# A graph attention and expert kernel on Trainium2: the ring of expert weights is placed 16 words further in SBUF

## The chip, the cores and the metric

The kernel runs on one core of one Trainium2 chip. The metric is the device time of the whole program in microseconds (us), the median of several runs. It computes in float32, apart from counts, one-hots and masks.

## What is computed

A node table x of 1250 x 768 goes through two graph attention layers (8 heads of 96, then 1 head of 768, over 40,000 edges) and then through a soft mixture of 64 experts with 16 slots each. The part that matters here is the mixture:

```python
phi_n = phi * rsqrt(sum(phi ** 2, axis=0) + 1e-6)
logits = einsum('bmd,npd->bmnp', x, phi_n)          # 1250 nodes x 1024 slots
D = softmax(logits, axis=1)                          # dispatch, over the nodes
C = softmax(logits.reshape(b, m, n * p), axis=-1)    # combine, over the slots
Xs = einsum('bmd,bmnp->bnpd', x, D)
hdn = layernorm(Xs) * ln_g + ln_b
hdn = gelu(einsum('bnpd,ndh->bnph', hdn, w1) + b1)   # w1: 64 x 768 x 1536
Ys = einsum('bnph,nhd->bnpd', hdn, w2) + b2          # w2: 64 x 1536 x 768
Y = einsum('bsd,bms->bmd', Ys, C)
```

Each expert has two weight matrices of 4.7 MB, used once, for 16 slots: 604 MB for 64 experts.

## The kernel before

All of SBUF that the kernel uses is one tensor, `arena`, of 53,200 four-byte words in each of 128 partitions. The helper `at(off, ...)` gives a view of it that begins at word `off`, so the place of every buffer is a number written out by hand. In the built program the arena itself begins 16,512 bytes into each partition; 16,512 is 129 x 128, so it is a multiple of 128 and not of 256.

The program has three stages. First the features, the edge counts and the two attention layers. Their buffers stand at their own offsets: `W1A` for weights that arrive in pieces of 1536 bytes per partition (line 359), `AVEC`, `X` and others. Then the logits: x is normalised, transposed (`XC`, `XCT`), multiplied with the transposed slot vectors `PHT` (line 1517), and the result is kept whole in `L`, 10 tiles of 125 nodes x 1024 slots. Then the experts, in 8 groups of 8 (`ST = 8`, `GE = 8`).

The expert weights come through a ring `RG` of 3 slots (`RING`), each of 4 x 1536 words per partition (`RW = QUAD * HID`, 24,576 bytes, a multiple of 256). A piece `n` fills one slot: `fetch(n)` on the SyncE queue waits until TensorE has used piece n - 3 (`w_used`), and then issues two DMAs (line 460). Each DMA brings, to each of the 128 partitions, two contiguous rows of 1536 words (6144 bytes), one for each of two experts. A group has 24 pieces: 12 of w1 (`up`, line 1622) and 12 of w2 (`down`, line 1654). There are 192 pieces and 384 such DMAs. TensorE waits for a piece with `landed(n)`. The first three pieces are fetched as soon as the second attention layer has released the memory (`o2_psum`), while the logits are still computed; the others follow one by one as slots come free. Beside each piece TensorE works for other groups (`beside`: dispatch sums on line 1545, transposes, output parts on line 1582). At the end the last group's output parts are added to x by VectorE (line 1259), and the result is stored.

The offsets stand in this order, and each follows from the one before: `L_OFF`, then `L` (10,240 words), the ring, `PHT`, `XG`, `YS`, `CMB`, `GT`, `BT`, `FB1T`, and the working area `FW` with `XC`, `XCT`, `XGS`, `HTS`, `HS`, `HB`, `DC`, `B2G`, `ONES`. `SM` is a separate area behind it for small things, the identity matrix `IDENT` among them; an assertion keeps the two apart.

Of the kernel before, what the change touches and what calls it, by code (L numbers as in the profile page):

```python
# [93 lines left out]
def gnn_ffn(nc, x, src, dst, W1, a_src1, a_dst1, b1, W2, a_src2, a_dst2, b2,  # L94
            phi, ln_g, ln_b, w1, fb1, w2, fb2, out):
    with ExitStack() as ctx:
# [7 lines left out]
        def at(off, *shape, parts=128, dtype=F32):  # L104

            n = 1
            for s in shape:
                n *= s
            size = 2 if dtype in (BF16, F16, U16) else 4
            words = (n * size + 3) // 4  # L110
            assert off + words <= WORDS, (off, words)
            v = arena[0:parts, off:off + words]
            if dtype != F32:
                v = v.bitcast(dtype)
            v = v[:, 0:n]
            if len(shape) == 2:
                v = v.rearrange("p (a b) -> p a b", b=shape[1])
            elif len(shape) == 3:
                v = v.rearrange("p (a b c) -> p a b c", b=shape[1], c=shape[2])
            elif len(shape) == 4:  # L120
                v = v.rearrange("p (a b c d) -> p a b c d", b=shape[1], c=shape[2], d=shape[3])
            return v
# [27 lines left out]
        WK = G_OFF + 4704  # L150
# [6 lines left out]
        ADB2 = at(WK + 3754, NODES)  # L157
        RB2 = at(WK + HSP * 8, NODES)
        ALDR = at(4000, NODES, parts=HEADS)
        SM = WK + 8583  # L160
        IDENT = at(SM, 128)
        ALDC = at(SM + 128, NT, HEADS, parts=NP)
        ALSC = at(SM + 208, NT, HEADS, parts=NP)
        ALSU = at(SM + 288, NT, HEADS, parts=NP)
        ALSL = at(SM + 368, NT, HEADS, parts=NP)
        MCOL = at(SM + 448, HT, parts=NP)
        TCOL = at(SM + 454, HT, parts=NP)
# [55 lines left out]


        X2 = at(0, NT, D + 1, parts=NP)
        L_OFF = 7696
        L = at(L_OFF, NT, SLOTS, parts=NP)
        RG_OFF = L_OFF + NT * SLOTS
        RG = [at(RG_OFF + RW * s, QUAD, HID) for s in range(RING)]
        PHT_OFF = RG_OFF + RING * RW  # L230
        PHT = at(PHT_OFF, KD, SLOTS)
# [120 lines left out]
        def _(sp):  # L352
# [93 lines left out]
            def fetch(n):  # L446
# [7 lines left out]
                for q in range(0, QUAD, 2):  # L454
# [3 lines left out]
                    else:  # L458
                        rows = w2[bass.ds(e, 2, step=SUB), 256 * k:256 * k + 256, :].rearrange("q (p j) d -> p q (j d)", j=2)
                    sp.dma_start(RG[slot][:, q:q + 2, :], rows).then_inc(w_in[slot], 16)  # L460

# [832 lines left out]
        def _(pe):  # L1294
# [309 lines left out]
            def up(g):  # L1604
# [11 lines left out]
                for u in range(USES):  # L1616
# [3 lines left out]
                    for j in range(HID // 512):  # L1620
                        for q in range(QUAD):
                            last = m.matmul(ps[32 * q:32 * q + 32, j, :], XGS[:, k, q, PSLOT * b:PSLOT * b + 32],  # L1622
                                            RG[slot][:, q, 512 * j:512 * j + 512], start=(u == 0), stop=(u == USES - 1), skip_group_check=True)
                    last.then_inc(w_used, 1)
# [12 lines left out]
            def down(g):  # L1637
# [9 lines left out]
                for u in range(USES):  # L1647
# [3 lines left out]
                    for j in range(2):  # L1651
                        for f in range(2):
                            for q in range(QUAD):
                                last = m.matmul(ps[32 * q:32 * q + 32, 3 + f, 0:HALF], HTS[:, 2 * k + j, q, PSLOT * b:PSLOT * b + 32],  # L1654
                                                RG[slot][:, q, D * j + HALF * f:D * j + HALF * f + HALF],
                                                start=False, stop=(u == USES - 1 and j == 1), skip_group_check=True)
# [37 lines left out]
```

## Time and profile before

| | us |
|---|---|
| median of 3 runs | 2508.22 |
| lowest, highest | 2506.24, 2515.97 |
| the profiled execution | 2502.64 |
| its span, from the first to the last instruction | 2500.9 |

| engine | busy us | share of the span |
|---|---|---|
| TensorE, matmul | 1773.5 | 71% |
| TensorE, weight load | 776.5 | 31% |
| VectorE | 831.1 | 33% |
| ScalarE | 480.9 | 19% |
| GpSimd | 348.3 | 14% |
| DMA queue of SyncE, share of the 16 DMA engines | | 65.1% |

The shares are means over stages that have different limits, so they have to be read by stretch. The profile cuts the span into 40 slices of 62.5 us: the attention layers fill the first 14, the logits the 14th to the 17th, the experts the rest.

### The profile page before, as it was taken

The page shows a single profiled execution, that of the slowest core. Times are in us where ns is not written, and L with a number is a line of the kernel's source. Part 1 is how long each engine was busy: PE and PEld are TensorE (multiplying, and loading weights), DVE is VectorE, ACT ScalarE, POOL GpSimd, SP SyncE. Part 2 cuts the span into 40 slices and gives each one's busy share as a digit, 9 for nine tenths or more (in the row PEclk, how much of TensorE's full clock was granted, in tenths as well). Part 3 has the DMA queues.
Part 4 walks back from the last instruction along what each step waited for, and adds up shares of the span by engine and source line. Part 5 has one row for each costly group of instructions (what it writes and reads, how often), then busy time and mean ns, then how long its engine had stood idle before and what let it go on. Part 6 is the DMA issues. An engine that isn't in the chain of part 4 may idle for free.

```text
span 2500.9 us, 22864 instructions
## 1 busy us (share of the span) xinstructions
PE 1773.5 (71%) x8951; PEld 776.5 (31%) x8951; DVE 831.1 (33%) x1378; ACT 480.9 (19%) x687; POOL 348.3 (14%) x272
## 2 busy tenths in 40 slices
PE   0799377778999888767666676667676676665666
PEld 0455234345656444322122122122122122121222
DVE  4898899995323311210110110111111111100102
ACT  0011577887322021110010010010010010000000
POOL 4000677776240000000000000000000000000000
PEclk9999697889999999888888889888988888887878
DMA  5000111111050300399999999999999999999998
GB/s 117 1 0 20 62 53 56 56 55 47 31 125 1 151 0 0 147 416 416 417 416 416 417 411 417 417 412 417 417 404 417 416 416 417 416 410 417 417 413 312
DMA packets 133968, 647.98 MB, mean 259 GB/s; under 512 B 19142, under 2 KB 22214, under 8 KB 133873
## 3 DMA queue, kind: packets, MB, share of 16 engines
q1 hardware_dynamic: 133873, 646.65, 65.1%
q8 instruction: 67, 1.10, 0.2%
q14 instruction: 28, 0.23, 0.0%
HBM read 638.80 MB, written 3.98 MB: 257 GB/s over the span
## 4 chain that ended last, share of the span: by engine, by line
DMA 45%; PE 28%; DVE 6%; ACT 5%; issue 3%; SPq 1%; POOL 0%; DVEq 0%; ACTq 0%
DMA arena<-in_L_ffn_w_dram 44%; PE ps L1654 6%; PE ps L1467 5%; PE ps L1622 5%; PE ps L1517 4%; PE ps L1431 2%; ACT ps L638 1%; PE ps L1380 1%; DVE arena L1028 1%; DVE ps L987 1%; ACT arena L629 1%; SPq L460 1%; PE ps L1545 1%; PE ps L1582 1%; DMA arena<-row_dram 1%
## 5 line engine op out<-in xcount | busy, mean ns | idle before, releaser
L1622 PE MATMUL ps<-arena 128*32 128x512 f32 x2304 | 339.7, 734 | 253.7 <-DMA arena<-in_L_ffn_w_dram 251.6
L1654 PE MATMUL ps<-arena 128*32 128x384 f32 x3072 | 356.9, 621 | 199.7 <-DMA arena<-in_L_ffn_w_dram 199.7
L1259 DVE SCALAR_TENSOR_TENSOR arena<-ps,arena 125x384 f32<-125x384 f32 x160 | 98.8, 618 | 517.0 <-PE ps L1582 514.7
L1380 PE MATMUL ps<-arena 125*97 125x313 f32 x640 | 229.1, 504 | 52.6 <-DVE arena L1028 45.5
L1654 PEld LDWEIGHTS ps<-arena 128*32 128x32 f32 x3072 | 108.3, 133 | 432.5 <-DMA arena<-in_L_ffn_w_dram 250.8
L527 POOL TENSOR_TENSOR arena<-arena 125x626 f32<-125x626 f32 x160 | 221.8, 1409 | 45.7 <-ACT arena L629 37.6
L1622 PEld LDWEIGHTS ps<-arena 128*32 128x32 f32 x2304 | 76.6, 127 | 470.7 <-DMA arena<-in_L_ffn_w_dram 279.5
L569 POOL COPY arena<-arena 128x384 f32<-128x384 f32 x14 | 6.7, 508 | 1200.1 <-PE ps L1622 1069.9
L1204 DVE RECIPROCAL arena<-ps 128x1 f32<-128x1 f32 x8 | 1.3, 168 | 505.7 <-PE ps L1545 505.7
L1380 PEld LDWEIGHTS ps<-arena 125*97 125x97 f32 x640 | 113.1, 190 | 153.8 <-DVE arena L1028 65.6
L1028 DVE SCALAR_TENSOR_TENSOR arena<-ps,arena 125x626 f32<-125x626 f32 x160 | 127.9, 801 | 29.5 <-ACT ps L638 29.5
L638 ACT ACTIVATE ps<-arena 125x626 f32<-125x626 f32 x160 | 124.3, 777 | 53.6 <-DVE arena L1028 41.5
L1467 PE MATMUL ps<-arena 125*125 125x384 f32 (+1 forms) x400 | 130.4, 486 | 0.8 <-ACT arena L661 0.8
L1545 PE MATMUL ps<-arena 125*128 125x384 f32 (+1 forms) x320 | 126.9, 524 | 2.6 <-DVE arena L1186 2.6
L629 ACT ACTIVATE arena<-arena 125x626 f32<-125x626 f32 x160 | 128.3, 803 | 0.0
L1582 PE MATMUL ps<-arena 128*125 128x384 f32 x320 | 124.2, 515 | 1.1 <-issue 1.1
L780 ACT ACTIVATE arena<-arena 128x1 f32<-128x1 f32 x8 | 1.6, 203 | 577.6 <-DVE arena L1212 577.6
L1517 PE MATMUL ps<-arena 128*125 128x512 f32 x240 | 111.9, 625 | 0.0
L987 DVE SCALAR_TENSOR_TENSOR ps<-arena,ps 125x626 f32<-125x626 bf16 x128 | 111.0, 867 | 2.2
L1325 PE MATMUL ps<-arena 125*125 125x500 f16 x320 | 80.2, 400 | 23.1 <-DVE arena L916 23.1
L916 DVE TENSOR_SCALAR arena<-arena 125x500 f16<-125x500 f16 x320 | 86.8, 345 | 18.3 <-PE ps L1325 18.2
L1467 PEld LDWEIGHTS ps<-arena 125*125 125x125 f32 x400 | 74.3, 187 | 54.3 <-ACT arena L661 1.4
(205 smaller groups left out, 1535.2 us busy)
## 6 DMA issues: line engine op xcount, KB each, us to landing
arena<-in_L_ffn_w_dram SPq DMA_DIRECT2D x384, 1536.0 KB, 16.1
arena<-in_x_dram SPq DMA_DIRECT2D x2, 3360.0 KB
arena<-al_dram SPq DMA_DIRECT2D x16, 313.0 KB, 3.9
arena<-row_dram SPq DMA_DIRECT2D x16, 312.5 KB, 3.6
arena<-in_L_gnn_W_dram SPq DMA_DIRECT2D x12, 384.0 KB, 6.3
arena<-row_dram SPq DMA_DIRECT2D x16, 273.4 KB, 4.2
out_dram<-arena SPq DMA_DIRECT2D x5, 672.0 KB
arena<-in_L_ffn_phi_dram SPq DMA_DIRECT2D x1, 3072.0 KB, 29.2
```

The source lines that it names most:

```text
L527: g.tensor_tensor(RL[u % 4], RL[u % 4], R2B[b % 3][0:NP, :], ALU.add).then_inc(summed, 1)
L629: a.activation(RL[u % 4], ADB[b % 2][0:NP, :], ACT.Relu, scale=1 - SLOPE, bias=ALSU[:, k, h:h + 1]).then_inc(upper_ready, 1)
L638: a.activation(XB[u % 2], two(RL[u % 4]), ACT.Exp, bias=ALSL[:, k, h:h + 1]).then_inc(e_ready, 1)
L987: v.scalar_tensor_tensor(out=MAXB, in0=edges, scalar=al, in1=MAXB, op0=ALU.add, op1=ALU.max).then_inc(max_step, 1)
L1028: v.scalar_tensor_tensor(out=two(PR[u % 3]), in0=XB[u % 2], scalar=1.0, in1=two(CNT3[:, k, base:base + HSP]), op0=ALU.min, op1=ALU.mult).t ...
L1380: last = m.matmul(OUTB[:, f, :], H1[:, k, b % HEADS, :], PR[u % 3][:, HS2 * f:HS2 * f + HS2], start=(k == 0), stop=(k == NT - 1))
L1467: last = m.matmul(ps[0:NP, 4 + 2 * s + f, 0:HALF + f], P2[k][:, NP * i:NP * i + NP], H2[:, k, f * HALF:f * HALF + HALF + f], start=(k == 0 ...
L1517: last = m.matmul(ps[0:NP, 2 + 2 * (i % 2) + f, :], XCT[i % 2][:, k, :], PHT[:, k, 512 * f:512 * f + 512], start=(k == 0), stop=(k == KD - 1))
L1545: last = m.matmul(ps[:, b + f, 0:HALF + f], DC[:, k, :], X2[:, k, f * HALF:f * HALF + HALF + f], start=(k == 0), stop=(k == NT - 1))
L1582: m.matmul(ps[0:NP, 5 + q % NPB, 0:HALF], CTC[:, NP * i:NP * i + NP], YS[e % 4][:, f * HALF:f * HALF + HALF], start=True, stop=True).then_ ...
L1622: last = m.matmul(ps[32 * q:32 * q + 32, j, :], XGS[:, k, q, PSLOT * b:PSLOT * b + 32], RG[slot][:, q, 512 * j:512 * j + 512], start=(u == ...
L1654: last = m.matmul(ps[32 * q:32 * q + 32, 3 + f, 0:HALF], HTS[:, 2 * k + j, q, PSLOT * b:PSLOT * b + 32], RG[slot][:, q, D * j + HALF * f:D ...
```

## The change

```diff
@@ -157,7 +157,7 @@
         ADB2 = at(WK + 3754, NODES)
         RB2 = at(WK + HSP * 8, NODES)
         ALDR = at(4000, NODES, parts=HEADS)
-        SM = WK + 8583
+        SM = WK + 8599
         IDENT = at(SM, 128)
         ALDC = at(SM + 128, NT, HEADS, parts=NP)
         ALSC = at(SM + 208, NT, HEADS, parts=NP)
@@ -223,9 +223,10 @@
 
 
         X2 = at(0, NT, D + 1, parts=NP)
-        L_OFF = 7696
+        L_OFF = 7712
         L = at(L_OFF, NT, SLOTS, parts=NP)
         RG_OFF = L_OFF + NT * SLOTS
+        assert RG_OFF % 32 == 0
         RG = [at(RG_OFF + RW * s, QUAD, HID) for s in range(RING)]
         PHT_OFF = RG_OFF + RING * RW
         PHT = at(PHT_OFF, KD, SLOTS)
```

`L`, the ring and everything that follows from it begin 16 words, 64 bytes, further; so does `SM`, which makes the room. No instruction is added, removed, moved to another engine or given another wait, and no size changes: only addresses differ. The buffers of the attention layers stay where they were, except the small ones in `SM`.

For the ring: `RG_OFF` was 17,936 words, 71,744 bytes, which is 64 past a multiple of 128. It is now 17,952 words, 71,808 bytes, a multiple of 128. With the arena's own start the ring began 88,256 bytes into the partition, 192 past a multiple of 256; it now begins at 88,320, which is 345 x 256. Slots and rows are multiples of 256 bytes, so this holds for every row that the ring receives. The places in DRAM that the rows come from do not change.

## Rows read from the trace of the kernel before

**Rows 1.** The page, the span in 40 slices (legend in tenths; GB/s moved by DMA).
```profile
PE   0799377778999888767666676667676676665666
...
PEclk9999697889999999888888889888988888887878
DMA  5000111111050300399999999999999999999998
GB/s 117 1 0 20 62 53 56 56 55 47 31 125 1 151 0 0 147 416 416 417 416 416 417 411 417 417 412 417 417 404 417 416 416 417 416 410 417 417 413 312
```

**Rows 2.** Stretches of the expert stage; columns in the first line.
```profile
core 0: us, PE busy (x) PEld busy (x) DVE busy (x) ACT busy (x) POOL busy (x), PEclk, DMA share, GB/s
...
1040.00:1240.00 200.00, 137.00 (x868) 45.10 (x864) 19.27 (x26) 12.37 (x12) 0.96 (x2) 0.86 1.01 414
1240.00:1440.00 200.00, 132.04 (x861) 43.68 (x849) 19.26 (x26) 12.37 (x12) 0.96 (x2) 0.89 1.02 416
...
1840.00:2040.00 200.00, 134.55 (x868) 46.73 (x872) 32.95 (x47) 14.94 (x15) 1.92 (x4) 0.87 1.01 413
...
2240.00:2440.00 200.00, 124.65 (x820) 38.58 (x812) 16.38 (x23) 9.38 (x10) 0.00 (x0) 0.80 1.02 416
```

**Rows 3.** Who SyncE's queue waited for, 1050 to 2501 us (total, times, longest).
```profile
SPq L460 <- PE ps L1654: 623.6, 93, 14.7
SPq L460 <- PE ps L1622: 618.6, 93, 9.4
```

**Rows 4.** Groups by line, same stretch: busy, mean ns | idle before, releaser.
```profile
L1654 PE MATMUL ps<-arena 128*32 128x384 f32 x3072 | 356.9, 621 | 199.7 <-DMA arena<-in_L_ffn_w_dram 199.7
L1622 PE MATMUL ps<-arena 128*32 128x512 f32 x2232 | 328.7, 733 | 251.6 <-DMA arena<-in_L_ffn_w_dram 251.6
```

**Rows 5.** The page, DMA issues: count, KB each, median us to landing.
```profile
arena<-in_L_ffn_w_dram SPq DMA_DIRECT2D x384, 1536.0 KB, 16.1
```

**Rows 6.** The chain that ended last, its final pieces: start, us, what.
```profile
2460.91 17.64 DMA arena<-in_L_ffn_w_dram
2478.55 0.04 issue
2478.60 2.79 PE ps L1654 x32
2481.38 1.13 issue
2482.51 13.15 PE ps L1582 x40
2495.66 0.02 issue
2495.68 0.62 DVE arena L1259
```

**Rows 7.** Stretches with the first expert pieces after an idle time of the DMA.
```profile
853.00:857.00 4.00, 1.28 (x8) 1.05 (x9) 1.82 (x5) 1.06 (x3) 0.93 (x4) 0.79 1.02 422
...
1042.00:1046.00 4.00, 4.00 (x32) 1.35 (x28) 0.00 (x0) 0.00 (x0) 0.00 (x0) 1.00 1.02 423
1042.00:1048.00 6.00, 5.77 (x36) 2.03 (x32) 0.00 (x0) 0.00 (x0) 0.00 (x0) 1.00 1.01 421
```

**Rows 8.** Stretches in which rows of 32, 1536 and 3072 bytes arrive.
```profile
3.00:7.00 4.00, 0.00 (x0) 0.00 (x0) 0.00 (x0) 0.00 (x0) 4.00 (x1) 1.00 0.48 27
...
20.00:23.00 3.00, 0.00 (x0) 0.00 (x0) 0.00 (x0) 0.00 (x0) 0.00 (x0) 1.00 1.05 390
...
734.00:738.00 4.00, 4.00 (x14) 2.27 (x13) 2.42 (x5) 0.00 (x0) 4.00 (x3) 1.00 1.03 398
```

**Rows 9.** The stage of the logits: stretch 903 to 1040 us, without DMA.
```profile
903.00:1040.00 137.00, 113.65 (x347) 54.70 (x349) 34.93 (x49) 30.20 (x45) 1.10 (x2) 0.90 0.00 0
```

**Rows 10.** The chain, the same stage: start, us, what.
```profile
933.35 12.01 PE ps L1517 x24
946.43 1.23 DVE arena L1155
949.34 10.32 PE ps L1517 x24
```

**Rows 11.** The stretch of the expert stage in which the weights came slowest.
```profile
1850.00:1950.00 100.00, 66.19 (x478) 23.54 (x482) 15.28 (x23) 5.39 (x6) 0.00 (x0) 0.87 1.00 409
```

## The prediction

> **What bounds the kernel now.** I read the slices first, then the stretches of the last stage, then the waits, then the end of the chain. In the slices [rows 1] the DMA engines are nearly idle from the second to the 16th, start in the 17th, and from the 18th they are full: 22 slices at 9 tenths or more, at 404 to 417 GB/s, and a last one that the end cuts short. TensorE shows 6 or 7 tenths in the same slices, so it isn't what fills them. The stretches [rows 2] say it in numbers: the engines' packets take 1.01 or 1.02 times the whole time of all 16 DMA engines, the rate is 413 to 416 GB/s, and in 200 us TensorE is busy for 125 to 137. There is no gap that an earlier issue could fill; only the speed of a packet counts.
>
> The waits agree, if read with care. SyncE's queue waits 1242 us for TensorE [rows 3], which looks as if TensorE held the DMA back. But TensorE in turn sits idle for 200 us and 252 us before its two groups of expert matmuls, waiting for a landing [rows 4]. Both waits are the same loop, seen from both ends: a slot comes free, its refill queues behind the refills of the other slots, and lands a median 16.1 us later [rows 5]. Since the DMA engines never stop between, the loop runs at their pace. Its length fits: 378 DMAs of 1536 KB remain after the first six, 594.5 MB, which is 1429 us at 416 GB/s; the stretch from 1040 us to the last landing, 2460.91 + 17.64 = 2478.55 [rows 6], is 1438 us.
>
> So 1438 of the 2501 us are proportional to the time of a packet of 6144 bytes: 16 engines x 6144 bytes / 416 GB/s = 236.3 ns. One ns on it is 0.42%, or 6.1 us of the program. Behind the last landing come 2.79 + 1.13 + 13.15 us of TensorE work, VectorE and the store, the same as before whatever the ring does.
>
> **The change, part by part.** No instruction is added or removed and no wait is changed, so there are only four things to price.
>
> 1. *Rows of the ring begin elsewhere.* 98,304 rows of 6144 bytes used to begin 192 bytes past a multiple of 256 and now begin on one. The trace of before has no ring at another offset, so I bound the effect by its other rows. The first is a stretch with the same offset, but right after an idle time of the DMA: 422, 423 and 421 GB/s [rows 7], 16 x 6144 / 422 = 232.9 ns for a row. The old offset doesn't stand in the way of that rate; what makes 416 of it later is something else, which sets in as the 16 engines lose the common start. The second is the engines' time for other row lengths [rows 8], worked out as share x 16 x bytes / rate. Rows of 32 bytes (the edge lists): 0.48 x 16 x 32 / 27 = 9.1 ns. Rows of 1536 bytes (the first layer's weights, whose 12 places begin at 36, 68, 100 and so on past a multiple of 256, none on one, and none even on a multiple of 32): 1.05 x 16 x 1536 / 390 = 66.2 ns. The line through these two gives 9.1 + 6112 x 57.1 / 1504 = 241.2 ns for 6144 bytes, with about 2 ns of rounding; the ring takes 1.02 x 16 x 6144 / 416 = 241.0 ns. Three kinds of destination with three kinds of offset lie on one line of a fixed part and a part per byte. So the value I take is nothing. A gain is bounded by the 422 GB/s of the first pieces, as if the whole difference to 416 were the offset's: 1.4%, 1438 x (1 - 416 / 422) = 20.4 us. A loss is bounded by the slowest stretch, 409 GB/s [rows 11]: 1438 x (416 / 409 - 1) = 24.6 us. Neither reason nor row excludes either sign, but the line lies nearest to zero.
>
> One row speaks for an effect. Slot vectors in rows of 3072 bytes also begin 192 past a multiple of 256, and run at 398 GB/s, 123.5 ns a row. A line by rate alone through the 1536-byte rows (16 x 1536 / 390 = 63.0 ns) and the ring's first pieces (232.9 ns) gives 119.6 ns there and 236.3 - 232.9 = 3.4 ns less than the ring's steady value. Both are 3 to 4 ns above it, with the same offset. I take this as the late loss of the common start rather than as the offset, because the first pieces have that offset too and lie on the line; it is why the gain keeps a chance.
>
> The Trainium skill, page "DMA: Bandwidth & Descriptors", section "How a descriptor splits into AXI transactions", says that a transfer not starting on a multiple of 256 bytes has its first transaction begin at the boundary below, and pays beats of 32 bytes for the bytes before its start. By that rule a row of the ring had 6 unused beats and one transaction more than 24, and now has neither. By the page's own beat of 32 bytes at 850 MHz this would be an estimated 7 ns a row.
>
> 2. *TensorE reads the ring, `PHT`, `DC`, `XGS` and `HTS` 64 bytes further.* In the expert stage it is busy for 62 to 69% of a stretch [rows 2], so even 5% on every matmul (7 us in 200) stays under the DMA. In the stage of the logits it is on the chain, 12.01 or 10.32 us for each tile with 1.23 us of VectorE between [rows 10], and busy for 113.65 of 137 us [rows 9]. The same shape and engine take the same time from any tile in this trace, so I put it at zero; 1% would be 1.1 us there and 0.2 us in the tail [rows 6].
>
> 3. *ScalarE, VectorE and GpSimd read and write moved tiles.* On the chain is line 1155, 1.23 us for each of 10 tiles [rows 10]. The tiles were 4-byte words at a multiple of 64 bytes and still are: zero, or 1% of 12 us.
>
> 4. *`SM` moves.* It holds columns and the identity, whose content and size are the same: zero.
>
> The sum is 2502.64 + 0 = 2502.64 us on the profiled execution's own scale, its span of 2500.9 and 1.7 us around it. That execution lies 5.6 us under the median of the runs, 2508.22, which is one of three between 2506.24 and 2515.97. The new median is to be compared with the old one, so I predict 2508.0 us.
>
> **The rivals.**
>
> *Whole beats saved.* If each ring row now saves the six 32-byte beats below its start, the price by rows of this trace is 6 x 32 bytes x (232.9 - 63.0) / 4608 ns = 7.1 ns of 236.3, 3.0%, 1438 x 0.030 = 43 us: 2465 us. For it speaks the 3072-byte row above. Against it: the first pieces reach 422 GB/s with the old offset, and the line through rows of 32 and 1536 bytes leaves nothing for the ring to lose beyond 2 ns of rounding. TensorE would not take the place of the DMA, as it has a third of the stage free. This is what the rule of the Trainium skill on "DMA: Bandwidth & Descriptors" gives. Chance 4%.
>
> *A part of it.* The 3.4 ns between the first pieces and the steady stream come from rows that straddle a boundary, once the engines no longer run in step. Then the stream runs at 422 from end to end: 20 us less, 2488 us. Chance 9%.
>
> *Slower.* All rows of all 16 engines now begin on the same large boundary, and if this brings the engines' writes or reads into each other's way, the difference between the first pieces and the steady stream grows instead. The slowest stretch shows how far it can go, 409 GB/s, 24.6 us: 2533 us. It decides from a rate of 416 / (1 + 12.5 / 1438) = 412.4 GB/s. What speaks for it is only that the rate does fall from 422 to 416 as the transfers mix; against it, that the destinations of before also all had one and the same offset. Chance 7%.
>
> *The change does not do what it says.* The arena could lie where 16 words do not give a multiple of 128. It begins at 16,512 = 129 x 128, so the ring is on a multiple of 128, and of 256 as well. What is left is that the old place was already as good, which is my forecast.
>
> **How the numbers follow.** Measurements of this kernel can tell about 0.5% from no change, 12.5 us either way: 2495.7 to 2520.8. The forecast of no change has 80%, the two gains 13%, the loss 7%. The range should leave out no more than 20%; it reaches down to the partial gain and its bound, 2487, and up to the spread of the runs above the median (7.8 us) with half of the bound of the loss, 2521. It leaves out the whole gain and most of the loss.
>
> **What would show it.** In the changed profile the steady stretches should again read 1.01 to 1.02 and 413 to 417 GB/s, the landing 16.1 us, the first pieces 421 to 423. The whole gain would read 428 or 429 in the steady stretches, the partial one 422, the loss 409. If the first pieces rise above 425 as well, a row itself has become cheaper and the argument by the line is wrong; if only the steady value rises, it is the mixing. TensorE's lines 1517, 1622 and 1654 should keep their mean times up to the granted clock. A time outside the range with the same rate would have to come from the 1040 us before the stream, where I find nothing that the change touches.

## The result, and the profile after

The changed kernel takes 2481.72 us (median of 4 runs, 2479.26 to 2487.81) against 2510.48 us for the kernel before in the same comparison (2506.24 to 2515.97). The ratio is 0.9888, with a 95% interval of 0.9867 to 0.9908: 1.1% faster. The forecast was no change at 2508.0 us, with a range of 2487 to 2521.

The profiled execution took 2480.80 us, its span is 2479.1 us. The slices of the page, to be set beside [rows 1]:

```profile
PE   0799377788999988867677667676676666665766
...
PEclk9999688978899999888888888889888888887888
DMA  5000211111140120199999999999999999999997
GB/s 118 1 0 1 78 48 52 53 57 47 48 111 15 68 85 0 47 425 424 424 425 418 425 425 425 425 414 423 425 423 425 425 423 425 425 425 425 425 419 307
```

In the expert stage, from the 18th slice on, everything looks as before except for the last line. Where its undisturbed slices read 416 and 417 GB/s, they now read 424 and 425. The stretches say the same; they answer to [rows 2], with the one of [rows 11] below them:

```profile
1240.00:1440.00 200.00, 141.44 (x864) 46.02 (x864) 19.27 (x26) 12.37 (x12) 0.96 (x2) 0.85 1.01 423
1440.00:1640.00 200.00, 139.67 (x860) 45.05 (x860) 19.26 (x26) 12.37 (x12) 0.96 (x2) 0.85 1.02 425
...
1850.00:1950.00 100.00, 65.42 (x474) 22.92 (x470) 15.78 (x24) 5.08 (x6) 0.00 (x0) 0.90 1.01 424
```

The share of the DMA engines is again 1.01 to 1.02. They were full before and are full now: no gap was closed, each row takes less of an engine's time. TensorE feels it from the other side, as shorter waits for a landing. The groups of its two expert lines (busy, mean ns, idle before; the numbers are one higher than in [rows 4], since the assertion adds a line), from the page:

```profile
L1623 PE MATMUL ps<-arena 128*32 128x512 f32 x2304 | 350.7, 755 | 228.4 <-DMA arena<-in_L_ffn_w_dram 226.2
L1655 PE MATMUL ps<-arena 128*32 128x384 f32 x3072 | 356.0, 620 | 190.0 <-DMA arena<-in_L_ffn_w_dram 190.0
...
arena<-in_L_ffn_w_dram SPq DMA_DIRECT2D x384, 1536.0 KB, 15.8
```

251.6 + 199.7 = 451.3 us of waiting [rows 4] have become 226.2 + 190.0 = 416.2, and the median landing 15.8 us instead of 16.1 [rows 5]. That TensorE's matmuls of line 1623 show 755 ns instead of 733 costs nothing, as it still waits for the DMA. It isn't the ring's new place either: with the ring left at its old place they show 752 ns in one run below (`e2_behind_moved`) and 732 ns in another (`e6_both_192`).

The chain gives the account in full. Its pieces (start, us, what) at the beginning of the stream, and at its end:

```profile
1039.62 8.16 PE ps L1623 x48
1047.79 1.49 PE ps L1546 x4
1049.28 2.75 PE ps L1623 x24
1052.46 18.54 DMA arena<-in_L_ffn_w_dram
...
2436.39 18.73 DMA arena<-in_L_ffn_w_dram
2455.13 0.04 issue
2455.17 4.38 PE ps L1655 x32
2459.56 1.14 issue
2460.70 13.15 PE ps L1583 x40
2473.85 0.02 issue
2473.87 0.62 DVE arena L1260
```

For comparison, the same place before, the same 48 matmuls of the first two pieces:

```profile
1033.88 8.20 PE ps L1622 x48
1042.08 1.49 PE ps L1545 x4
1043.57 2.76 PE ps L1622 x24
```

From the end of those 48 matmuls to the last landing it was 2478.55 - 1042.08 = 1436.5 us, and is 2455.12 - 1047.78 = 1407.3 us: 29.1 us less, against 28.8 us between the medians. The profiled pair differs by only 21.8 us, because in this execution the stages ahead of the stream took 5.7 us more and the last piece found TensorE 1.6 us longer at work (4.38 instead of 2.79 us). The logits' part is not longer: their first tile begins 5.8 us later (863.91 instead of 858.09), so the delay lies in the attention layers, where only the small buffers in `SM` have moved. It doesn't come with the change either. In a run below with every tile in SBUF where the changed kernel has it (`e5_source_64`), the 48 matmuls end at 1041.78 us, as early as before. The changed kernel's own runs are spread over 8.6 us.

### The profile page after: what moved, and what is told of

Read it like the earlier page. It is cut to its first block, busy times and chain, and to the rows that moved or that the text cites. A ratio compares the mean times of both kernels' runs of the same rounds, so it can differ in the third digit from the quotient of the medians.

```text
span 2479.1 us, 22864 instructions
## 1 busy us (share of the span) xinstructions
PE 1783.5 (72%) x8951; PEld 779.7 (31%) x8951; DVE 829.5 (33%) x1378; ACT 481.4 (19%) x687; POOL 347.6 (14%) x272
## 4 chain that ended last, share of the span: by engine, by line
DMA 45%; PE 29%; DVE 6%; ACT 4%; issue 3%; SPq 1%; POOL 0%; DVEq 0%; ACTq 0%
DMA arena<-in_L_ffn_w_dram 44%; PE ps L1655 6%; PE ps L1468 5%; PE ps L1623 5%; PE ps L1518 4%; PE ps L1432 2%; PE ps L1381 2%; ACT ps L639 1%; DVE arena L1029 1%; DVE ps L988 1%; SPq L461 1%; PE ps L1546 1%; ACT arena L630 1%; DMA arena<-row_dram 1%; PE ps L1396 1%
## 5 line engine op out<-in xcount | busy, mean ns | idle before, releaser
L1623 PE MATMUL ps<-arena 128*32 128x512 f32 x2304 | 350.7, 755 | 228.4 <-DMA arena<-in_L_ffn_w_dram 226.2
## 6 DMA issues: line engine op xcount, KB each, us to landing
arena<-in_L_ffn_w_dram SPq DMA_DIRECT2D x384, 1536.0 KB, 15.8
```

## Experiments

"k bytes past a boundary" is counted from a multiple of 256 bytes of the partition's own address, with the arena's 16,512 in it: the kernel before has its ring at 192, the changed one at 0. Each median is compared with runs of the kernel before that were made beside it, 2506.95 to 2509.77 us. Of each code change the lines that matter are shown; `...` stands for others between them.

### Ring or something beside it

The ring and all behind it moved, `L` left where it was:

```diff
-        SM = WK + 8583
+        SM = WK + 8599
-        RG_OFF = L_OFF + NT * SLOTS
+        RG_OFF = L_OFF + NT * SLOTS + 16
```

> The logits tile L stays at word 7696; the ring and all behind it begin 16 words further, on a multiple of 256 bytes. Theory A (the place of the ring makes the gain, by a packet of 6144 bytes that takes 234 ns instead of a spread above it): steady stretches at 425 GB/s as in the changed kernel, landing 15.8 us, about 2482 us. Theory B (the place of L or of what reads it makes it): 416 GB/s, about 2508 us.

Measured: 2479.74 us, ratio to before 0.9875 (0.9843 to 0.9907).

Then the ring left at 192, and only what is behind it moved:

```diff
-        SM = WK + 8583
+        SM = WK + 8599
-        PHT_OFF = RG_OFF + RING * RW
+        PHT_OFF = RG_OFF + RING * RW + 16
```

> L and the ring stay where they were before, 192 bytes past a multiple of 256; PHT, DC, XGS, HTS, SM and all else behind the ring begin 16 words further. Theory A (the ring): 416 GB/s in the steady stretches and about 2508 us. Theory C (what TensorE and the other engines read beside it): 425 GB/s and about 2482 us.

Measured: 2510.12 us, ratio 0.9999 (0.9982 to 1.0016). The rates by slice of the first and of the second:

```profile
GB/s 118 1 0 14 59 47 54 57 57 46 48 92 34 51 101 0 34 425 422 425 425 421 425 425 417 425 419 425 425 425 425 425 424 425 425 412 425 425 408 310
```

```profile
GB/s 117 1 0 18 62 47 55 53 56 48 39 125 1 148 4 0 140 416 411 416 416 415 416 416 417 416 412 417 417 411 416 417 416 417 417 405 417 417 401 300
```

425 GB/s in the first and 416 to 417 in the second: the place of the ring makes the whole gain. `L` has no part in it, since the first run left it where it was, and neither have the tiles behind the ring that the engines read beside the stream. Single slices are some GB/s lower in both rows, as in every row of this kernel; the undisturbed ones are compared.

### Which multiple counts

The changed lines with other numbers: 48 words further than before (128 past a boundary), 32 words (64 past), 17 words (4 past). The first of the three:

```diff
-        SM = WK + 8583
+        SM = WK + 8631
-        L_OFF = 7696
+        L_OFF = 7744
```

> As the changed kernel, but everything 48 words further than before instead of 16: the ring begins on a multiple of 128 bytes, 128 past a multiple of 256. If a multiple of 128 is what counts, as the change has it: 425 GB/s, about 2482 us. If only a multiple of 256 counts, so that a row of 6144 bytes covers 24 pieces of 256 bytes and not 25: 416 GB/s, about 2508 us.

Measured: 2505.27 us, ratio 0.9986 (0.9972 to 0.9999).

> 32 words further than before: the ring begins 64 bytes past a multiple of 256. If a multiple of 64 were enough the kernel before would have been fast, so 425 GB/s is expected by neither theory of alignment. By both, 416 GB/s and about 2508 us. If the cost grows with the bytes from the boundary below to the start of the row (2 beats of 32 bytes here, 6 before), the rate lies between, near 422 GB/s and 2489 us.

Measured: 2507.56 us, ratio 0.9993 (0.9978 to 1.0009).

> Everything 17 words further than before: the ring begins 4 bytes past a multiple of 256, on no multiple of 32. If the cost is one of a row's 25th piece of 256 bytes, whatever the start: 416 GB/s in the steady stretches, about 2508 us, as at 64, 128 and 192. If a start off a multiple of 32 bytes costs more (97 beats of 32 bytes for each half of a row, or partly written beats): below 416 GB/s, 414 or less, and over 2515 us.

Measured: 2516.06 us, ratio 1.0035 (1.0023 to 1.0047). The rates by slice of the ring at 128, at 64 and at 4:

```profile
GB/s 117 1 0 22 60 47 54 50 53 54 40 125 1 131 21 0 121 416 417 417 417 412 417 415 417 417 415 418 417 417 417 417 408 417 417 416 417 417 415 303
```

```profile
GB/s 116 1 0 34 49 52 56 49 50 49 39 124 1 118 33 0 115 416 417 417 417 408 416 415 417 416 406 417 417 411 417 416 415 417 417 404 417 417 416 298
```

```profile
GB/s 117 1 0 34 49 52 56 57 56 44 31 124 1 151 0 0 172 414 414 415 413 414 414 408 414 414 409 414 415 407 414 414 412 415 414 405 415 414 414 293
```

128 bytes past a boundary is a multiple of 128, just what the change names, and it brings 0.3% at most, by its interval. The gain came because 16 words happened to lead to a multiple of 256. The arena's own start has to be counted in: by the offset in the arena alone, the slow place at word 17,984 is the multiple of 256 (71,936 bytes, 281 x 256), and the fast one at word 17,952 is 128 past one. Nor does the cost grow with the distance: with 64, 128 or 192 bytes between the boundary and the start, the undisturbed slices read 417, 417 and 416 to 417. The start at 4 bytes, which is no multiple of 32 either, costs more, 414 GB/s and some 8 us. This is one place, and `L` and all behind the ring moved by the same 17 words, so that the multiple of 32 is what counts there isn't shown.

### Which end of the transfer

The changed kernel with its rows read from DRAM at a shifted place (here 16 words, with the ring at 0; in the second run 48 words, with the ring at 192). `w2` is shifted likewise. As the shifted view is one expert shorter, the last pair of experts, 61 and 63, is read as 60 and 62; the number of rows and bytes stays the same, and both kernels compute with wrong weights.

```diff
-                    e = g * GE + SUB * q + b
+                    e = min(g * GE + SUB * q + b, NEXP - 2 - SUB)
+                    size = (NEXP - 1) * D * HID
...
-                        rows = w1[bass.ds(e, 2, step=SUB), 128 * k:128 * k + 128, :].rearrange("q p h -> p q h")
+                        rows = w1.rearrange("e p h -> (e p h)")[16:16 + size].rearrange("(e p h) -> e p h", p=D, h=HID)
+                        rows = rows[bass.ds(e, 2, step=SUB), 128 * k:128 * k + 128, :].rearrange("q p h -> p q h")
```

> The changed kernel (ring on a multiple of 256 bytes), but each DMA reads its rows 16 words further in DRAM, so that the reads begin 64 bytes past the places of the original rows; the experts' results are wrong by that. If a row costs more whenever either end covers 25 pieces of 256 bytes: 416 GB/s in the steady stretches and about 2508 us. If only the end in SBUF counts: 425 GB/s and about 2482 us.

Measured: 2478.56 us, ratio 0.9887 (0.9871 to 0.9904).

> The kernel before (ring 192 bytes past a multiple of 256), with the rows read 48 words further in DRAM, so that both ends begin at the same distance from a boundary; the experts' results are wrong by that. If what costs is the shift between the two ends, it is gone: 425 GB/s, about 2482 us. If each end costs for itself and both run side by side: 416 GB/s, about 2508 us. If the costs of both ends add up: 407 GB/s, about 2540 us.

Measured: 2507.95 us, ratio 0.9999 (0.9988 to 1.0010). The rates by slice, first and second:

```profile
GB/s 118 1 0 12 72 49 57 45 55 55 40 126 1 101 52 0 79 424 424 425 425 418 425 425 424 425 413 424 425 418 424 425 422 425 425 423 425 425 408 311
```

```profile
GB/s 117 1 0 22 60 50 58 49 53 53 35 125 1 150 1 0 142 416 416 417 416 413 417 416 417 416 408 417 417 414 417 416 402 417 416 416 417 417 415 300
```

Moving the reading end by 64 or by 192 bytes changes nothing, alone or together with the other, and the shift between the ends doesn't matter either. Only the place in SBUF does. All rows of these runs are multiples of 256 bytes long, so a row that begins off a boundary also ends off one; which of its two ends costs, the runs don't separate. The theory that either end costs for itself has fallen with the first of the two, that of the shift with the second.

### A cost per row or per byte

The same bytes in other rows, which puts weights in wrong places, so these four runs are good for their time alone. Twice as many of 3072 bytes (`w2` likewise):

```diff
-                        rows = w1[bass.ds(e, 2, step=SUB), 128 * k:128 * k + 128, :].rearrange("q p h -> p q h")
+                        rows = w1[bass.ds(e, 2, step=SUB), 128 * k:128 * k + 128, :].rearrange("q p (j d) -> p j q d", j=2)
...
-                    sp.dma_start(RG[slot][:, q:q + 2, :], rows).then_inc(w_in[slot], 16)
+                    sp.dma_start(RG[slot][:, q:q + 2, :].rearrange("p a (j d) -> p a j d", j=2), rows).then_inc(w_in[slot], 16)
```

> The changed kernel, with each row of 6144 bytes fetched as two of 3072 in another order (halves of two experts exchanged, so the experts' results are wrong). Packets of 3072 bytes on multiples of 256. The packets of 3072 bytes elsewhere take 121 ns at best, and a packet starts some 3 ns before the end of the one ahead (234 ns against 425 GB/s = 231.3 ns): about 118 ns, 416 GB/s, about 2510 us.

Measured: 2503.60 us, ratio 0.9986 (0.9973 to 1.0000).

> The same with the ring 192 bytes past a multiple of 256. If an unaligned start costs a fixed time for each row (236.3 - 231.3 = 5.0 ns), the packet takes 5 ns of 118 more: 399 GB/s, about 2570 us, as the slot vectors of the kernel before with the same length and offset (398 GB/s). If it costs in proportion to the bytes (2.1%): 407 GB/s, about 2540 us.

Measured: 2562.25 us (two runs), ratio 1.0218 (1.0196 to 1.0239). And half as many of 12288 bytes (`w2` likewise):

```diff
-                    e = g * GE + SUB * q + b
+                    e, c = g * GE + SUB * (q + k % 2) + b, k // 2
...
-                        rows = w1[bass.ds(e, 2, step=SUB), 128 * k:128 * k + 128, :].rearrange("q p h -> p q h")
+                        rows = w1[e, 256 * c:256 * c + 256, :].rearrange("(p j) h -> p (j h)", j=2)
...
-                    sp.dma_start(RG[slot][:, q:q + 2, :], rows).then_inc(w_in[slot], 16)
+                    sp.dma_start(RG[slot][:, q:q + 2, :].rearrange("p a h -> p (a h)"), rows).then_inc(w_in[slot], 16)
```

> The changed kernel, with each DMA fetching one row of 12288 bytes per partition of one expert instead of two of 6144 of two experts (the weights of an expert then meet the wrong features, so the experts' results are wrong). Rows of 3072 bytes took 16 x 3072 / 416 = 118.2 ns of an engine, rows of 6144 bytes 231.3: 113.1 for 3072 bytes and 5 fixed. A row of 12288 bytes is then 457.5 ns: 430 GB/s, 16 us less than the changed kernel, about 2465 us. If a packet holds no more than 6144 bytes: 425 GB/s, about 2482 us.

Measured: 2462.78 us, ratio 0.9819 (0.9802 to 0.9837).

> The same with the ring 192 bytes past a multiple of 256. With a fixed cost of 5 ns for each row that starts off a multiple of 256: 462.5 ns, 425 GB/s, about 2482 us. In proportion to the bytes (2.1%): 421 GB/s, about 2494 us.

Measured: 2479.33 us (two runs), ratio 0.9887 (0.9864 to 0.9910). The rates by slice, in the order of the four runs:

```profile
GB/s 117 1 0 24 58 51 52 54 55 45 39 125 1 113 39 0 107 416 416 417 417 405 416 417 416 416 416 417 416 406 417 416 416 416 416 417 416 416 408 320
```

```profile
GB/s 114 1 0 50 31 51 55 56 55 47 27 122 1 148 1 0 259 401 401 401 401 401 401 394 401 401 400 401 401 391 401 401 400 401 401 391 401 401 400 309
```

```profile
GB/s 119 1 0 1 78 48 51 55 58 47 49 117 10 68 86 0 34 430 422 428 430 422 429 430 420 429 429 429 429 428 429 430 424 430 428 421 430 429 427 311
```

```profile
GB/s 118 1 0 10 74 47 49 52 57 47 48 92 35 52 101 0 30 427 424 425 426 425 426 425 425 425 422 425 425 424 426 425 414 425 426 424 426 426 422 302
```

An engine's time for a row is 16 x bytes / rate. From the undisturbed slices, with the rate in brackets; "stream" is the time from the end of the 48 matmuls to the last landing, read from the chain of each trace as above:

| row, bytes | ring at 0, ns | ring at 192, ns | difference, ns | difference of the streams, us | of the medians, us |
|---|---|---|---|---|---|
| 3072 | 118.2 (416) | 122.6 (401) | 4.4 | 55.1 | 58.6 |
| 6144 | 231.3 (425) | 235.7 (417) | 4.4 | 29.1 | 28.8 |
| 12288 | 457.2 (430) | 461.5 (426) | 4.3 | 9.9 | 16.6 |

By the rates the difference is the same for each length, within their rounding (0.15, 0.3 and 0.5 ns each). So it is a cost of each row, and the time lost goes with their number. Behind the first six DMAs each of the 16 engines has 378 x 256 / 16 = 6048 rows of 6144 bytes to move, and 29 us is 4.8 ns for each. With twice as many rows the loss is 55 to 59 us, 4.6 to 4.8 ns for each. With half as many it should be 14 us and lies between 10 and 17 us, 3.3 to 5.5 ns for each, so the longest rows bear the fixed cost out less exactly. The theory in proportion to the bytes would have given some 29 us in all three lines. The column for the ring at 0 also gives what is left. From its first two lines each 3072 bytes take 113.1 ns and each row 5.1 ns besides; that makes 457.5 ns for 12288 bytes, and 457.2 were measured.

### The slot vectors as well

```diff
-        PHR = at(CNT_OFF, ST, D)
+        PHR = at(CNT_OFF + 16, ST, D)
```

> The changed kernel, and the slot vectors' landing place PHR, until now 192 bytes past a multiple of 256, 16 words further as well. If its rows of 3072 bytes then run at 416 GB/s instead of 398, its 3.1 MB land 0.4 us earlier; they are needed only after the second layer's first output tiles, so no change of the whole: 2482 us, within 5 us of the changed kernel.

Measured: 2479.99 us, ratio 0.9891 (0.9870 to 0.9912), the changed kernel's 0.9888 again. The stretch in which the rows of `PHR` arrive, in this kernel (first two lines) and, below, in the changed one, each shortly after the load has the DMA engines for itself, which is at another time in each run:

```profile
738.00:742.00 4.00, 4.00 (x13) 2.25 (x13) 1.43 (x4) 0.00 (x0) 3.18 (x2) 1.00 1.03 410
739.00:743.00 4.00, 4.00 (x14) 2.26 (x13) 2.39 (x5) 0.00 (x0) 4.00 (x3) 1.00 1.03 412
```

```profile
739.00:743.00 4.00, 4.00 (x14) 2.37 (x13) 1.52 (x4) 0.00 (x0) 3.27 (x3) 1.00 1.03 390
740.00:744.00 4.00, 4.00 (x14) 2.34 (x13) 2.46 (x5) 0.00 (x0) 4.00 (x3) 1.00 1.04 400
```

The best stretch had 398 GB/s before [rows 8] and has 400 in the changed kernel; here it has 412. So the cost is there in another buffer too, if read from stretches of 4 us. The new place of `PHR` is an even multiple of 256 bytes (186 x 256) and the ring's rows begin on odd ones, so either will do. The whole does not move, as expected; of the 416 GB/s that were expected for the load, 412 came.

### The fastest version

The run with rows of 12288 bytes on a boundary, 2462.78 us, is the fastest, 19 us ahead of the changed kernel, but it mixes up the weights. A version that computes the same would need an expert's two neighbouring rows in one partition, where the packing of four experts side by side on TensorE now has four different experts in a slot. It was not built, so whether the matmuls keep their pace with it is open. Of versions with the right result the three with the ring on a boundary are the fastest, the changed kernel, the one with `PHR` moved too and the one with `L` left in place (2481.72, 2479.99 and 2479.74 us), and they are the same within their intervals.

## Why the prediction was wrong

**What bounds the kernel: right.** The stream of weights runs at the pace of the DMA engines, and TensorE did not take its place. A ns on each row was priced at 6.1 us, and the 4.4 ns by the rates are then 27 us of the 29 measured. The tail kept its size but for 1.6 us of TensorE's, and the median landing moved by 0.3 us with the rate.

**Part 1 of the change, the ring's rows: wrong, and the step that failed is "the value I take is nothing".** It rested on a line through the engines' time for rows of 32 and 1536 bytes, which met the ring's 241.0 ns at 241.2. But none of the 1536-byte rows began on a multiple of 256 either, and of the rows of 32 bytes, one behind the other from 184 past a boundary, none does. The cost is a fixed one for each row, and a line with a fixed part takes such a cost into that part, so three kinds of unaligned rows lie on one line whether it exists or not. A cost for each byte would have gone into the line's slope in the same way. The argument could only have seen a cost that differs with the offset, and from 64 to 192 bytes past a boundary the runs show no difference. In its place they show 4.4 ns for each row by the rates and 4.8 by the stream, 28.8 us of the whole. What would have been needed is a kind of row that begins on a boundary, and among those on the line there was none.

**The bound of the gain was too small.** The first pieces' 422 GB/s [rows 7] were taken as the most that the old offset could hide, 20.4 us; the gain is 29. But the changed kernel has no higher rate there. The 8 us behind the restart, and the 20 us after them, first before and then in the changed kernel:

```profile
1043.00:1051.00 8.00, 4.77 (x30) 1.35 (x28) 0.00 (x0) 0.00 (x0) 0.00 (x0) 0.93 1.01 421
1051.00:1071.00 20.00, 15.98 (x81) 4.37 (x82) 0.00 (x0) 0.00 (x0) 0.00 (x0) 0.77 1.01 417
```

```profile
1049.00:1057.00 8.00, 5.11 (x33) 1.56 (x36) 0.00 (x0) 0.00 (x0) 0.00 (x0) 0.91 1.02 423
1057.00:1077.00 20.00, 13.46 (x84) 4.05 (x76) 0.00 (x0) 0.00 (x0) 0.00 (x0) 0.95 1.02 426
```

So the first pieces tell nearly nothing of the offset, which shows only after them: with the old one the rate then falls to 417, with the new one it rises to 425 or 426. That the old offset "doesn't stand in the way" of 422 was true of these few microseconds and not of the stream. The stretches are also short for a rate to 1%: 1 us after the one that gave 422 the trace of before has 430 over 4 us.

**The row that spoke for an effect was right.** The slot vectors' 398 GB/s [rows 8], 3.9 ns above the line by rate alone, and the ring's 3.4 ns above its first pieces were a cost of 3 to 4 ns a row with the same offset. The runs show 4.4 to 4.8. It was set aside in favour of a loss of the common start. Something does set in late, but only with the old offset: it is the offset's own cost. That the size came so near is in part luck, since the 1536-byte rows at one end of its line are off a boundary themselves.

**The rivals.** The partial gain (422 GB/s, 2488 us, 9%) comes nearest, in sign, size and mechanism: rows that straddle a boundary lose time once the engines no longer run in step. Its price was too small, since the rate without that loss is 425 and not 422. The prediction's own sign, first pieces as before and only the steady rate higher, came in this form. The whole gain (43 us, 4%) had its price from six saved beats, and the runs at 64 and 128 show that beats don't count. By the Trainium skill, page "DMA: Bandwidth & Descriptors", section "How a descriptor splits into AXI transactions", each transaction must start on a multiple of 256 bytes, and the bytes fetched before an unaligned descriptor's start go unused and still cost beats. Worked out by that rule, a row of 6144 bytes off the boundary is 25 transactions and not 24. The runs fit one more transaction at the SBUF end, wherever the start is, with 4.4 ns as its cost; beats for the bytes before the start would cost more at 192 than at 64, and it doesn't (416 to 417 and 417 GB/s). At the reading end neither shows: with the reads shifted by 64 bytes the rate stays at 425. That an additional transaction is the cause is not shown; the runs show a fixed cost for each row. The loss (7%) didn't come. "The change does not do what it says" deserves a second look: it does, but the multiple of 128 that it names is not what counts.

**Parts 2 to 4, zero: right.** With everything behind the ring moved, `SM` too, and the ring and `L` left, the ratio is 0.9999; whether `L` moves as well makes no difference to be seen (0.9875 without, 0.9888 with it).

## What to carry to other kernels

When DMA into SBUF is the bound, look at where each row begins in the partition's own address, the base of the allocation included: here only a multiple of 256 bytes helped, and the gain is about 4.5 ns for each row that an engine moves, so short rows gain most (2.3% at 3072 bytes, 1.1% at 6144, 0.7% at 12288). Rows of twice the length save some 5 ns for each row less, 19 us here from 6144 to 12288 bytes. And before a zero is read off a line through other rows of the trace, ask whether those rows differ from the disputed one in the disputed property.

## What the runs showed of the hardware

- A row that begins off a multiple of 256 bytes in SBUF costs an engine 4.3 to 4.4 ns by the rates, for 3072, 6144 and 12288 bytes alike; by the time of the stream it is 4.6, 4.8 and 3.3 ns, by the medians 4.8, 4.8 and 5.5. For 6144 bytes the rate is the same at 64, 128 and 192 (416 to 417 GB/s). At 4 bytes past, off a multiple of 32, a row takes 16 x 6144 / 414 = 237.4 ns, 1.7 ns more than the others.
- Where it begins in DRAM made no difference at 64 bytes past the original place (425 GB/s), nor at 192 (416 to 417).
- In the first 8 us after an idle time of the DMA engines the offset hardly shows: 421 GB/s with the old one and 423 with the new one. After them it is 417 and 426. What spares the first pieces isn't settled: no run here tests it.
